# One four of scatters under way instead of two, with the pieces of the kernel ranked anew

### What does this kernel compute?

```python
x = x + 0.5 * _L0_ffn_ref(_layernorm(x), ...)     # 8 soft LoRA experts of rank 16
x = x + _L0_attn_ref(_layernorm(x), ...)          # Mamba2: 4 heads of 64, state 128
x = x + 0.5 * _L0_ffn_ref(_layernorm(x), ...)
x = x + 0.5 * _L1_ffn_ref(_layernorm(x), ...)     # top 2 of 8 experts, shared expert
x = x + _L1_attn_ref(_layernorm(x), ...)          # linear attention, 16 heads of 8
x = x + 0.5 * _L1_ffn_ref(_layernorm(x), ...)

# _L1_ffn_ref
scores = softmax(x_flat @ gate_w.T)
_, topk_ids = jax.lax.top_k(scores, 2)
w = scores * one_hot(topk_ids, 8).sum(axis=1)
gu = einsum('nh,eih->nei', x_flat, experts_gate_up)
h = silu(gu[..., :176]) * gu[..., 176:]
out = einsum('neh,ne->nh', einsum('nei,ehi->neh', h, experts_down), w)
shared = silu(x_flat @ shared_gate_w.T) * (x_flat @ shared_up_w.T) @ shared_down_w.T
return out + sigmoid(x_flat @ shared_expert_gate_w.T) * shared
```

### Which lines change?

The need and the wait of a four name the preceding four, where they named the one before that. All the tables of ranks but GAP, TAP_STEP and FOLD_AT have new values; the stages, their costs and their instructions stay.

```diff
-FIRST = [177.82, 370.46, -25.93, -76.55, -165.11, 314.87, 71.46, 191.43]
+FIRST = [-551.58, 541.37, 228.12, 334.63, -639.09, 371.57, 106.54, -99.7]
...
-SORTED = [-32.7, 164.91, 159.92, 469.36, 679.99, 79.15, -248.93, 706.41]
-PAIRED = [114.03, 309.91, 329.73, 75.24, 663.43, 51.59, 642.15, 1319.33]
-PACE = [2.96, 5.27, 20.02, 6.49, 13.67, 17.1, 42.71, -15.01]
-SENDS = [576.11, 347.38, 560.08, 395.87, 1181.36, 460.83, 487.46, 1487.3]
+SORTED = [-202.78, 737.18, 103.92, -318.07, 686.94, 407.11, -43.53, 758.92]
+PAIRED = [267.43, 577.58, 583.48, 41.67, 576.13, 143.3, 291.19, 1830.83]
+PACE = [6.38, 30.11, 20.39, 6.41, 22.17, 12.01, 72.24, -23.19]
+SENDS = [738.18, 105.05, 1007.69, 545.81, 737.9, 652.04, 723.0, 1722.2]
...
                     read = [landed(FOURS0[g] + order.index((m, 0)))] if k else []
-                    before = read + ([landed(four - 2)] if four > 1 else [])
+                    before = read + ([landed(four - 1)] if four else [])
```

More of the change, by code:

```diff
@@ L87 @@
 ATANH = [2.0 / (2 * k + 1) for k in range(8)]
-FIRST = [177.82, 370.46, -25.93, -76.55, -165.11, 314.87, 71.46, 191.43]
-AGAIN = [135.09, -90.43, 35.89, -371.33, 70.69, 179.13, 111.78, 168.67]
-MAMBA = [-220.03, -96.33, 78.29, 264.38, -151.98, 471.11, 141.78, 20.16]
-CHUNK_AT = [24.78, 17.98, 107.37, 30.64, 119.59, 76.35, 60.04, 58.75]
+FIRST = [-551.58, 541.37, 228.12, 334.63, -639.09, 371.57, 106.54, -99.7]
+AGAIN = [184.52, -306.41, 103.87, -1035.79, -45.38, 168.94, -573.27, 134.37]
+MAMBA = [-566.98, -1048.89, 115.6, 632.32, -1043.59, 384.05, 747.75, -274.62]
+CHUNK_AT = [589.66, -304.75, -149.79, 66.39, 168.8, -334.9, 337.57, -252.03]
 GAP = 4.9
@@ L97 @@
 FOLD_AT = 35.0
-FINISH = [-305.87, -201.54, 114.35, 474.7, -295.47, -181.02, -274.43, 323.21]
-GATED = [-11.43, -133.19, -158.57, 76.13, -162.99, 505.12, 362.04, 400.45, 281.55, 239.66, 732.22, 287.58, 521.08, 474.66, 830.89, 142.36]
-SORTED = [-32.7, 164.91, 159.92, 469.36, 679.99, 79.15, -248.93, 706.41]
-PAIRED = [114.03, 309.91, 329.73, 75.24, 663.43, 51.59, 642.15, 1319.33]
-PACE = [2.96, 5.27, 20.02, 6.49, 13.67, 17.1, 42.71, -15.01]
-SENDS = [576.11, 347.38, 560.08, 395.87, 1181.36, 460.83, 487.46, 1487.3]
-COMBINED = [483.37, 1115.6, 235.96, 1220.17, 561.43, 485.91, 564.42, 974.8, 540.42, 422.97, 383.1, 861.48, 1268.44, 1218.07, 37.76, 450.92]
-KV = [831.0, 572.61, 477.07, 668.17, 703.32, 143.36, 348.82, 1183.73]
-SECOND = [106.36, 504.52, 512.03, 86.27, 677.0, 889.22, 604.12, 634.52]
+FINISH = [-230.25, -488.38, -85.7, 744.9, -117.14, -262.13, -459.97, -245.57]
+GATED = [24.53, -162.92, -215.58, 193.91, -267.51, 862.78, -44.81, 375.08, 261.25, -34.02, 673.9, 486.22, 195.22, 820.28, 657.39, 225.56]
+SORTED = [-202.78, 737.18, 103.92, -318.07, 686.94, 407.11, -43.53, 758.92]
+PAIRED = [267.43, 577.58, 583.48, 41.67, 576.13, 143.3, 291.19, 1830.83]
+PACE = [6.38, 30.11, 20.39, 6.41, 22.17, 12.01, 72.24, -23.19]
+SENDS = [738.18, 105.05, 1007.69, 545.81, 737.9, 652.04, 723.0, 1722.2]
+COMBINED = [-372.52, 1001.46, -178.67, 1408.51, 1138.2, 1204.43, 903.05, 1949.33, 881.86, 190.25, 254.65, 509.51, 1837.86, 1493.35, -588.99, 445.6]
+KV = [1106.57, 391.01, 867.72, 594.74, 1220.54, 134.4, 642.06, 768.75]
+SECOND = [-268.24, 394.01, 567.43, 86.22, 558.83, 1086.03, 166.73, 172.62]
 TAPPED_BY = [sum(len(TAPPED[k // BLK_PER_BATCH]) for k in range(b)) for b in range(NBLK + 1)]
```

### What does the profiler show before the change?

The page is one execution under the profiler, slowest core; times in us unless marked ns, Lnnn a source line. Parts: engine busy times, 40 slices in busy tenths (PEclk is TensorE's granted clock), DMA queues, the critical chain, the costliest instruction groups (busy, mean ns, idle before and its releaser), DMA issues.

```text
span 886.2 us, 15952 instructions
## 1 busy us (share of the span) xinstructions
PE 800.2 (90%) x4890; PEld 621.2 (70%) x4890; DVE 557.8 (63%) x1900; ACT 571.7 (65%) x1335; POOL 528.4 (60%) x648
## 2 busy tenths in 40 slices
PE   7999999989999898799999996998899899989883
PEld 6678678568778677668687675775676676767662
DVE  5497678868648675767973565659878365273113
ACT  4899788758887876688664652674375556364451
POOL 4149354386544688626677367757647867747653
PEclk9999999999999999999998998999999999999997
DMA  9930000020000001200114112312211242241423
GB/s 303 408 156 1 1 1 1 13 73 1 25 25 23 13 32 55 87 10 22 34 52 132 34 43 64 117 46 84 56 54 43 64 141 64 77 128 61 125 73 122
DMA packets 55651, 63.49 MB, mean 72 GB/s; under 512 B 7483, under 2 KB 47419, under 8 KB 55355
## 3 DMA queue, kind: packets, MB, share of 16 engines
q1 hardware_dynamic: 45299, 41.21, 15.1%
q0 software_dynamic: 9984, 20.60, 7.1%
q10 hardware_dynamic: 288, 0.67, 0.2%
HBM read 27.53 MB, written 34.92 MB: 70 GB/s over the span
## 4 chain that ended last, share of the span: by engine, by line
PE 36%; POOL 24%; issue 12%; DVE 10%; DMA 10%; ACT 8%; SPq 0%; POOLq 0%; DVEq 0%; ACTq 0%
POOL sorted_x L1718 14%; PE psum L529 6%; PE psum L800 6%; POOL sent_y L1728 5%; DMA sent_y<-e_y,e_sx 4%; PE psum L820 4%; PE psum L609 4%; DMA e_sx<-sorted_x 3%; PE psum L678 2%; PE psum L734 1%; PE psum L739 1%; ACT f_xn L1370 1%; PE psum L749 1%; PE psum L524 1%; PE psum L599 1%
## 5 line engine op out<-in xcount | busy, mean ns | idle before, releaser
L1728 POOL DMA_INDIRECT sent_y<-e_y,e_sx x184 | 182.5, 992 | 121.8 <-ACT e_y L1557 78.3
L1718 POOL DMA_INDIRECT sorted_x<-g_xn,r_slot x128 | 128.9, 1007 | 38.6 <-issue 28.9
L800 PE MATMUL psum<-gu_w,e_sx 128*128 x368 | 128.9, 478 | 0.6 <-ACT g_s L1529 0.3
L1252 DVE TENSOR_TENSOR e_h<-e_h,psum 128x352 f32<-128x352 f32 x96 | 47.8, 502 | 108.7 <-ACT e_h L1549 108.5
L820 PEld LDWEIGHTS psum<-d_w,e_h 88*128 88x128 f32 x736 | 91.6, 193 | 17.4 <-issue 15.6
L820 PE MATMUL psum<-d_w,e_h 88*128 x736 | 99.0, 279 | 3.1 <-ACT e_h L1375 1.6
L1557 ACT ACTIVATE e_y<-psum,e_sx 128x128 f32<-128x128 f32 x184 | 57.7, 362 | 61.5 <-PE psum L820 59.8
L800 PEld LDWEIGHTS psum<-gu_w,e_sx 128*128 128x128 f32 x368 | 66.5, 199 | 28.0 <-issue 8.6
L1549 ACT ACTIVATE e_h<-psum 128x352 f32<-128x352 f32 x96 | 42.7, 450 | 53.2 <-PE psum L800 52.9
L1375 ACT ACTIVATE e_h<-psum 88x512 f32<-88x512 f32 x96 | 54.1, 571 | 34.4 <-PE psum L529 33.8
L524 PE MATMUL psum<-ones 128*128 128x128 f32 x422 | 62.7, 290 | 4.3 <-POOL ones L1752 2.7
(11 more groups left out here) (241 smaller groups left out, 1922.8 us busy)
## 6 DMA issues: line engine op xcount, KB each, us to landing
e_sx<-sorted_x SPq DMA_DIRECT2D x88, 130.0 KB, 2.2
sorted_x<-c_ys SPq DMA_DIRECT2D x8, 975.0 KB, 19.6
c_ys<-sent_y SPq DMA_DIRECT2D x14, 512.0 KB, 4.7
sorted_x<-c_ys SPq DMA_DIRECT2D x8, 520.0 KB, 19.5
sent_y<-e_y,e_sx POOLq DMA_INDIRECT x184, 2.3
xs<-in_x SPq DMA_DIRECT2D x8, 256.0 KB, 7.0
sorted_x<-g_xn,r_slot POOLq DMA_INDIRECT x128, 2.3
out<-xs SPq DMA_DIRECT2D x7, 256.0 KB, 2.5
```

Source lines behind the costliest of these rows:

```text
L800: last = e.matmul(two.banks[j].tile[:, 0:2 * IEXP], e_xT[k % SXS][:, j, :], gu_w[:, bass.ds(which[j] * (2 * IEXP), 2 * IEXP)], start=True, ...
L1718: e.indirect_dma_start(out=sorted_x[g], out_offset=bass.IndirectOffsetOnAxis(ap=r_slot[n][:, k, t:t + 1], axis=0), in_=rows[:, j, :], in_o ...
L1728: e.indirect_dma_start(out=sent_y[g], out_offset=bass.IndirectOffsetOnAxis(ap=e_sx[k % SXS][:, j, DM:DM + 1].bitcast(U32), axis=0), in_=e_ ...
```

### How fast was the old version?

| | before |
|---|---|
| median of 3 runs | 897.58 us (894.15 to 899.65) |
| the profiled execution's own time | 887.75 us |
| its span | 886.2 us |
| granted TensorE clock, mean | 0.977 |
| PE busy | 800.2 us (90%) |
| POOL busy | 528.4 us (60%) |
| DVE busy, ACT busy | 557.8 us (63%), 571.7 us (65%) |

### What happened to the run time?

Run time went up by 1.9%.

| | before | changed |
|---|---|---|
| median of 10 runs | 898.67 us (890.57 to 903.77) | 916.84 us (906.18 to 921.05) |
| ratio to before | 1 | 1.0189, 95% interval 1.0141 to 1.0236 |
| the profiled execution's own time | 887.75 us | 919.89 us |
| its span, granted clock | 886.2 us, 0.977 | 918.6 us, 0.966 |

The changed kernel is 1.9% slower, 18 us between the medians. The two profiled executions lie 32 us apart, because that of before is 11 us under its median and that of the changed kernel 3 us over its own. So the price of a change is taken from the timed runs, and the traces show where it arises. The ratio leaves out runs in a slower state, two of the ten of the changed kernel and also its profiled execution, and so is not the quotient of the two medians, 1.020.

The account below looks back on a forecast made before the run. The prediction took TensorE to bound the kernel, busy 800.2 of 886.2 us. It summed 897.6 + 7 for the wait - 13 for the new order to about 891 us, range 872 to 914.

Parts of the forecast that it names:

- 7 for the wait: Scatter handovers on GpSimd: one group in eight is exposed for its whole 6.9 us, the rest hides: +7 us.
- 13 for the new order: Order of all pieces: takes away 12 us of TensorE's 23.1 us waits for sorted rows, one or two of others: -13 us.
- That TensorE bounds the kernel: TensorE is busy 800.2 of the 886.2 us span, and the change adds no work to it.
- GpSimd has room for the waits: GpSimd, busy 528.4 us and standing 78.3 us for results it sends back, has room for the added 55 us.
- The size at GpSimd: Handovers between fours inside a group: 24, three in each of eight groups, at 2.3 us, 55 us in all.
- The waits on which the change was to act: TensorE's idle time ending with the load of sorted rows, after GpSimd's scatters: 23.1 us in 15 waits.
- The other side: Three second-half groups pay 6.9 us each, the new order gives nothing back: 918 us; slower by over 1% had 0.25.

### Why was the prediction wrong?

**The main cause, as measured.** The kernel became 1.9% slower because GpSimd stands still until the preceding four of scatters has landed, 22.3 us in 15 waits, and five sixths of this reaches the end. With the same instructions in the same order and the wait put back to the landing two fours ago, the kernel took 896.91 us, 0.9981 of the time before; with the wait as changed it takes 916.84 us, 1.0189 of it. So the executed wait is worth some 19 us. In the two traces, 23.0 us apart, it shows as 14.0 us more of idle TensorE and as 9.0 us that the same matmuls take longer, at a mean granted clock of 0.966 against 0.977.

The forecast was 897.6 + 7 for the wait - 13 for the new order, 891 us. Two of its steps failed by about the same amount, the first by 12 us and the second by 11.

**That TensorE bounds the kernel, and that GpSimd has room for the waits.** The first holds on average: TensorE is 90% busy before and after. The second is the first step that failed. The forecast added GpSimd's idle time over the span (it is busy 528.4 of 886.2 us) and took it for room: "I estimate that one group in eight is exposed for its whole 6.9 us and that the rest hides: +7 us". The new waits did not use that room up: GpSimd still stands 79.0 us for the results that it sends back, against 78.3 before, and 22.3 us for landings besides. In the first group of the changed kernel there is no room behind the scatters. The next pieces of another layer are queued there, and TensorE waits on what they make: three waits of 4.5 us in all move the Mamba products behind the scatters 4.5 us later, and TensorE's matmuls that read them with them. With the wait alone added to the order of before, GpSimd stood 30.6 us and the kernel took 24.1 us more: four fifths reached the end, not one part in eight.

**The size at GpSimd.** The forecast had 24 handovers at 2.3 us, 55 us. The new wait alone gave 22 waits of 1.4 us, 30.6 us. So nearly all handovers wait, as the forecast had it, but its price for one was too high: the 2.3 us of a landing count from the start of the last scatter, and GpSimd is itself busy with that scatter for the first 0.96 us, which leaves 1.3 us to stand. This error, 55 against 31, was in the harmless direction, and the one above outweighed it.

**The new order was to take back 13 us.** This is the second step that failed. It was to halve the waits of TensorE for sorted rows. Executed with the old wait, the new order took 0.9981 to 0.9985 of the time before, with both intervals about 1 (0.9946 to 1.0018): 1 to 2 us by the ratios. With the same instructions as the changed kernel and the old wait, TensorE's waits for sorted rows are in fact 14.0 us, against 23.1 before, 9.1 of the 12 us that were forecast, and its whole idle time fell from 86.0 to 78.2 us. What the forecast put at nothing, as it held that the change adds no work to TensorE, is what TensorE has to do in return: it is busy 817.4 us against 800.2. Of these 17.2 us 11.8 are filler matmuls, products of ones by ones that the plan puts where it expects TensorE to wait, 516 of them against 422. These two traces were both granted 0.977 of the clock, and the new order is the longer by 9.4 us (895.6 against 886.2). Its timed runs make up for this at a higher clock than those of before beside them, 0.971 to 0.979 against 0.954 to 0.974. Why it runs at the higher clock is not shown.

In an order made for the new wait, the standing was 22.3 us instead of 30.6, and the ratio 1.0189 instead of 1.0272, though their intervals overlap. In the third group two sends between two fours leave 0.22 us of a wait. The 1.0189 is then the wait's price in an order already made for it. The scheduler could not keep the old ranks: with them and the new need its order took 977.77 us, in one run.

**The waits on which the change was to act.** They were named as TensorE's waits on the loads of sorted rows. This is half right: with the wait alone they grow from 23.1 to 40.8 us in the order of before, and from 14.0 to 20.6 us in the new order, 6.6 of the 14.0 us that TensorE is idle longer there. The rest comes in through other pieces behind the scatters, and through the clock, which the forecast named but gave no term: 9.0 us between the two traces. The forecast had also taken 86 us for all of TensorE's idle time, while 422 filler matmuls (62.7 us) were counted as busy in the page.

**The other side.** The forecast's strongest way to slower was 918 us, three groups of the second half paying 6.9 us each while the new order gives nothing back. The total is right by luck, and the part on the new order fits. The place is not right: seven of the eight groups have a wait for a landing, and none of them stands 6.9 us (4.7 at most). With the wait lifted in the first four groups alone, the ratio was 1.0115, by which 36% of its price came back, with 33% of the waiting there.

**What stays open.** Why the scheduler thought the wait nearly free in its new order is not shown. Its plan puts the wait at 2.9 us there where the chip puts it at some 19. Its value for a landing is not plainly too short: it takes 1.6 us (`ROWS`) from the end of GpSimd's own part, where the trace has 2.3 - 0.96 = 1.3 us in the median and 4.04 - 0.97 = 3.1 us for one scatter of the first group (192.09 to 196.13). A plan with a longer landing was not tried.

The Trainium skill, page "DMA: Bandwidth & Descriptors", section "Anatomy of one DMA — SWDGE (gpsimd) path", puts about 2.0 us of fixed time on each such DMA, most of it completion latency. It also says that a wait on a semaphore is taken by the issuing sequencer before dispatch. This case's traces agree: a scatter lands 2.3 us after its start in the median, though up to 5.4 us in single cases, and the wait appears as idle time of GpSimd, with everything behind it held back too.

### What carries over to other kernels?

A wait on an engine that runs in order is paid by all that is queued behind it, also by other layers; judge it by the next few instructions behind the wait and by who waits for them, not by the engine's idle share. What is left to stand is the landing less the engine's own part of the last transfer. To part the price of a wait from that of a new order, hold every instruction fixed and change only the executed wait: here one such kernel gave 0.9981 against 1.0189. And where a kernel fills its waits with matmuls, read the filler group before taking the busy share for work, and compare granted clocks before taking the idle time for the whole price.

### What did the runs show of the hardware?

The landing of a scatter is not constant. Its median is 2.3 us and its longest 5.4 us in the changed kernel. One scatter of the first group took 4.04 us, and that wait of 3.13 us is the longest of the 15; the same scatter, in the same place of the order with the wait lifted, took at most 2.6 us. With one four in flight instead of two the single scatter hardly changed: 984 ns of GpSimd on average, against 1007 before and 987 in the new order with the old wait, with the median landing at 2.3 us in all three. Less in flight bought nothing that these traces show.
